# Two sums over a graph matrix with layer norm: the 74-row tail strip goes first and is multiplied unpacked in pass 1

### What is the reference?

```python
# N = 1354, D = 512, float32
def adjacent_mat(adj):
    adj = adj + eye(N)
    deg = sum(adj, axis=1)
    dinv = where(deg > 0, deg ** -0.5, 0)
    return dinv[:, None] * adj * dinv[None, :]

S = adjacent_mat((adj + adj.T) * 0.5)
y = (adj @ S) @ x
out = layernorm(x + y)          # over the 512 columns, eps 1e-5
```

### What does the change do?

The tail strip moves from the ninth place of the loads and the tenth of pass 1 to the first of both. Its rows come in two column chunks (704 and 650) of 64 and 10 rows each, instead of the three column chunks of the first full strip. In pass 1 it is multiplied in three terms from 74 rows (24 matmuls in place of 16 packed ones); its high part is scaled in two pieces, of 256 and 1098 columns. The copies that pack it are still made, and only pass 2 waits for them. The diagonal of the first strip lies in its second chunk, and is awaited before the second sum.

```diff
-    LOADS = [0, 1, 2, 3, 4, 5, 6, 7, T, 8, 9]
-    PASS1 = [0, 1, 2, 3, 4, 5, 6, 7, 8, T, 9]
+    LOADS = [T, 0, 1, 2, 3, 4, 5, 6, 7, 8, 9]
+    PASS1 = [T, 0, 1, 2, 3, 4, 5, 6, 7, 8, 9]
     PASS2 = [T, 0, 1, 2, 3, 4, 5, 6, 7, 8, 9]
...
     def chunks(d):
-        return ((0, 512), (512, SW), (SW, N)) if d == 0 else ((0, SW), (SW, N))
+        return ((0, 704), (704, N)) if d == 0 else ((0, SW), (SW, N))
...
+    T_PIECES = ((0, 256), (256, N))
...
             for c, (c0, c1) in enumerate(chunks(0)):
-                sp.dma_start(ring_strip(0, P, c0, c1), adj[0:P, c0:c1]).then_inc(ca_here[c], 16)
+                sp.dma_start(ring_strip(0, SPLIT, c0, c1), adj[T * P:T * P + SPLIT, c0:c1]).then_inc(ca_here[c], 16)
+                sp.dma_start(ring_own[SPLIT:TAIL, 0, c0:c1], adj[T * P + SPLIT:N, c0:c1]).then_inc(ca_here[c], 16)
...
             for c, (c0, c1) in enumerate(chunks(0)):
-                act.dma_start(AT[:, 0, c0:c1], adjt[0:P, c0:c1]).then_inc(ct_here[c], 16)
+                act.dma_start(AT[:SPLIT, T, c0:c1], adjt[T * P:T * P + SPLIT, c0:c1]).then_inc(ct_here[c], 16)
+                act.dma_start(AT[SPLIT:TAIL, T, c0:c1], adjt[T * P + SPLIT:N, c0:c1]).then_inc(ct_here[c], 16)
...
                 if d == 0:
-                    pool.wait_ge(ca_here[0], 16)
+                    pool.wait_ge(ca_here[1], 32)
...
                 if k == T:
-                    nc.scalar.activation(t_hi[:TAIL, :N], ring_strip(d, TAIL, 0, N), ACT.Copy,
-                                         scale=dinv[:TAIL, k:k + 1]).then_inc(t_hi_done, 1)
+                    for c0, c1 in T_PIECES:
+                        nc.scalar.activation(t_hi[:TAIL, c0:c1], ring_strip(d, TAIL, c0, c1), ACT.Copy,
+                                             scale=dinv[:TAIL, k:k + 1]).then_inc(t_hi_done, 1)
...
-                dve.wait_ge(diag_done, d + 1)
                 for c, (c0, c1) in enumerate(chunks(d)):
+
+                    if d > 0 or c == 1:
+                        dve.wait_ge(diag_done, d + 1)
...
             pe.wait_ge(consts, 1)
             warm_up(WARM)
-            pe.wait_ge(ct_here[0], 16)
+            pe.wait_ge(ct_here[0], 32)
             warm_up(WARM2)
...
             for n, k in enumerate(PASS1):
                 first, last = n == 0, n == NT - 1
                 if k == T:
-                    pe.wait_ge(zeroed, 4)
-                    pe.wait_ge(x_packed, 64)
-                    pe.wait_ge(t_packed, 32)
+
+                    pe.wait_ge(x_hi_done, 1)
                     for m in range(G1):
-                        ins = packed_product(bank[m][:, :], m * P, P, T, first, last)
+                        for j, (c0, c1) in enumerate(T_PIECES):
+                            if c0 == m * P:
+                                pe.wait_ge(t_hi_done, j + 1)
+                        nc.tensor.matmul(bank[m][:, :], t_hi[:TAIL, m * P:m * P + P], v_hi[:TAIL, T, :],
+                                         start=True, stop=False)
+                    pe.wait_ge(x_lo_done, 1)
+                    for m in range(G1):
+                        nc.tensor.matmul(bank[m][:, :], t_hi[:TAIL, m * P:m * P + P], v_lo[:TAIL, T, :],
+                                         start=False, stop=False)
+                    pe.wait_ge(t_lo_done, 1)
+                    for m in range(G1):
+                        ins = nc.tensor.matmul(bank[m][:, :], t_lo[:TAIL, m * P:m * P + P], v_hi[:TAIL, T, :],
+                                               start=False, stop=False)
                     ins.then_inc(p1_done, 1)
                     continue
...
+            pe.wait_ge(zeroed, 4)
+            pe.wait_ge(x_packed, 64)
+            pe.wait_ge(t_packed, 32)
             for n, k in enumerate(PASS2):
```

More of the change, by code:

```diff
@@ L60, in chunks @@
     def chunks(d):
-        return ((0, 512), (512, SW), (SW, N)) if d == 0 else ((0, SW), (SW, N))
+        return ((0, 704), (704, N)) if d == 0 else ((0, SW), (SW, N))
     def s_count(d):
-        return sum(len(chunks(j)) for j in range(d + 1))
+        return 2 * (d + 1)
+    T_PIECES = ((0, 256), (256, N))
     def hi_pieces(k):
@@ L107, in gcn_residual_layernorm_kernel @@
         ident2 = sb("ident2", [P, P])
-        sums = sb("sums", [P, NT, 3])
-        sum01 = sb("sum01", [P, 1])
+        sums = sb("sums", [P, NT, 2])
         deg = sb("deg", [P, NT])
@@ L122, in gcn_residual_layernorm_kernel @@
         at_here = [sem(f"at_here{d}") for d in range(NT)]
-        ca_here = [sem(f"ca_here{c}") for c in range(3)]
-        ct_here = [sem(f"ct_here{c}") for c in range(3)]
+        ca_here = [sem(f"ca_here{c}") for c in range(2)]
+        ct_here = [sem(f"ct_here{c}") for c in range(2)]
         x_here = [sem(f"x_here{e}") for e in range(NX)]
@@ L131, in gcn_residual_layernorm_kernel @@
         s_done = sem("s_done")
-        sum_done = sem("sum_done")
         deg_done = sem("deg_done")
@@ L176, in x_landed @@
         def x_landed(d):
-            return 16 * (d // NX + 1) + (16 if LOADS[d] == T else 0)
+            return 16 * (d // NX + 1) + (16 if d % NX == loaded(T) % NX else 0)
         def res_landed(i):
@@ L232, in _ @@
                     if j == T:
-                        sp.wait_ge(t_hi_done, 1)
+                        sp.wait_ge(t_hi_done, 2)
                         sp.wait_ge(t_lo_done, 1)
@@ L250, in pack_t @@
             def pack_t(n, done):
-                sp.wait_ge(t_hi_done, n)
+                sp.wait_ge(t_hi_done, n + 1)
                 sp.wait_ge(t_lo_done, n)
@@ L300, in _ @@
                 if d == 0:
-                    pool.wait_ge(ca_here[0], 16)
+                    pool.wait_ge(ca_here[1], 32)
                 else:
-                    pool.wait_ge(a_here[d], 16 if k < FULL else 32)
+                    pool.wait_ge(a_here[d], 16)
                 nc.gpsimd.tensor_tensor(ring_strip(d, p, c, c + p), ring_strip(d, p, c, c + p), ident2[:p, :p],
@@ L423, in form_s @@
                 p = rows(k)
-                dve.wait_ge(diag_done, d + 1)
                 for c, (c0, c1) in enumerate(chunks(d)):
+                    if d > 0 or c == 1:
+                        dve.wait_ge(diag_done, d + 1)
                     if d == 0:
-                        dve.wait_ge(ca_here[c], 16)
-                        dve.wait_ge(ct_here[c], 16)
-                    else:
-                        dve.wait_ge(a_here[d], 16 if k < FULL else 32)
-                        dve.wait_ge(at_here[d], 16 if k < FULL else 32)
+                        dve.wait_ge(ca_here[c], 32)
+                        dve.wait_ge(ct_here[c], 32)
+                    else:
+                        dve.wait_ge(a_here[d], 16)
+                        dve.wait_ge(at_here[d], 16)
                     dst = S2[:, k, :] if c0 == SW and k < FULL else ring_strip(d, p, c0, c1)
@@ L435, in form_s @@
                                                    accum_out=sums[:p, k, c:c + 1]).then_inc(s_done, 1)
[L436 to L439, removed]
             def degree(d):
@@ L444, in degree @@
                 dve.wait_ge(s_done, s_count(d))
[L445 to L450, removed]
+                nc.vector.tensor_scalar(deg[:p, k:k + 1], sums[:p, k, 0:1], sums[:p, k, 1:2], 0.5, ALU.add,
                                         ALU.mult).then_inc(deg_done, 1)
@@ L473, in w_low @@
                 if k == T:
-                    dve.wait_ge(t_hi_done, 1)
+                    dve.wait_ge(t_hi_done, 2)
                     nc.vector.scalar_tensor_tensor(t_lo[:TAIL, :N], ring_strip(d, TAIL, 0, N), dinv[:TAIL, k:k + 1],
@@ L546, in _ @@
             dve.wait_ge(p2_done, 1)
-            dve.wait_ge(t_hi_done, 2)
+            dve.wait_ge(t_hi_done, 3)
             nc.vector.tensor_tensor(t_lo[:TAIL, :N], AT[:TAIL, T, :], words(t_hi[:TAIL, :N]),
```

### Where does the old version spend its time?

One profiled execution on the slowest core, in us unless ns is written; L12 is line 12 of the kernel. 1 busy time (PEld: TensorE's weight loads), 2 busy tenths in 40 slices (PEclk: granted clock), 3 DMA queues, 4 the chain that ended last, 5 costly groups with the idle time before them and its releaser, 6 DMA issues.

```text
span 175.8 us, 2136 instructions
## 1 busy us (share of the span) xinstructions
PE 167.8 (95%) x780; PEld 139.2 (79%) x780; DVE 104.5 (59%) x208; ACT 50.9 (29%) x70; POOL 22.7 (13%) x40
## 2 busy tenths in 40 slices
PE   6979999999999999999999999999999999999970
PEld 6968888888888887777788888888888888888970
DVE  6688997967998538184154637436364363541532
ACT  2144444324443356372171122112211122110000
POOL 1123423412441000000000101011010110100101
PEclk9999999999999999999999999999999999999996
DMA  5999999999943900012011022211312111101011
GB/s 176 405 415 413 410 404 413 401 181 319 406 122 74 297 0 2 0 35 60 0 37 34 0 75 82 85 60 60 119 50 75 60 35 60 60 4 60 2 57 35
DMA packets 8898, 24.53 MB, mean 140 GB/s; under 512 B 1162, under 2 KB 1418, under 8 KB 8888
## 3 DMA queue, kind: packets, MB, share of 16 engines
q1 hardware_dynamic: 8436, 23.68, 39.1%
q10 hardware_dynamic: 452, 0.71, 1.2%
HBM read 20.21 MB, written 2.77 MB: 131 GB/s over the span
## 4 chain that ended last, share of the span: by engine, by line
PE 87%; issue 4%; DMA 3%; DVE 2%; POOL 1%; ACTq 0%; POOLq 0%; ACT 0%; DVEq 0%
PE bank L582 18%; PE bank L580 18%; PE bank L581 18%; PE bank L619 9%; PE bank L624 9%; PE bank L629 9%; DMA AT<-in_adjt 3%; PE bank L587 3%; PE bank L586 3%; ACTq L352 0%; DVE stats L512 0%; DVE xs L509 0%; POOLq L82 0%; POOL power L307 0%; POOL rstd L312 0%
## 5 line engine op out<-in xcount | busy, mean ns | idle before, releaser
L581 PE MATMUL bank<-u_lo,w_hi 128*128 128x512 f32 (+1 forms) x96 | 35.6, 371 | 0.0
L582 PE MATMUL bank<-u_hi,w_lo 128*128 128x512 f32 (+1 forms) x96 | 35.6, 371 | 0.0
L580 PE MATMUL bank<-u_hi,w_hi 128*128 128x512 f32 (+1 forms) x96 | 35.6, 371 | 0.0
L386 ACT ACTIVATE w_hi<-AT 128x640 fp32r<-128x640 f32 (+1 forms) x22 | 15.7, 718 | 51.1 <-PE bank L587 28.3
L509 DVE TENSOR_TENSOR xs<-bank,xs 128x512 f32<-128x512 f32 (+1 forms) x12 | 7.8, 646 | 28.4 <-PE bank L587 28.4
L582 PE MATMUL bank<-v_hi,w_lo 128*128 128x512 f32 (+2 forms) x62 | 23.8, 383 | 0.0
L580 PE MATMUL bank<-v_hi,w_hi 128*128 128x512 f32 (+2 forms) x62 | 23.8, 383 | 0.0
L581 PE MATMUL bank<-v_lo,w_hi 128*128 128x512 f32 (+2 forms) x62 | 23.8, 383 | 0.0
L504 DVE TENSOR_TENSOR w_lo<-AT,w_hi 128x640 fp32r<-128x640 f32 (+1 forms) x22 | 17.4, 793 | 5.3 <-ACT w_hi L386 5.1
L312 POOL TENSOR_TENSOR rstd<-veps,mhalf 128x1 f32<-128x1 f32 (+1 forms) x11 | 6.0, 550 | 111.9 <-DVE veps L524 111.9
L580 PEld LDWEIGHTS bank<-u_hi,w_hi 128*128 128x128 f32 (+1 forms) x96 | 17.3, 181 | 3.2
(11 more groups left out here) (54 smaller groups left out, 179.6 us busy)
## 6 DMA issues: line engine op xcount, KB each, us to landing
AT<-in_adjt SPq DMA_DIRECT2D x9, 677.0 KB, 17.3
xs<-in_x SPq DMA_DIRECT2D x20, 256.0 KB, 5.5
ring_early<-in_adj SPq DMA_DIRECT2D x7, 677.0 KB, 17.1
out<-xs SPq DMA_DIRECT2D x10, 256.0 KB, 2.0
ring_own<-in_adj SPq DMA_DIRECT2D x2, 677.0 KB, 12.0
ring_own<-in_adj SPq DMA_DIRECT2D x2, 256.0 KB, 4.0
AT<-in_adjt ACTq DMA_DIRECT2D x2, 256.0 KB, 4.2
t_hi<-t_hi SPq DMA_DIRECT2D x2, 253.9 KB
```

The source lines that it names most:

```text
L386: nc.scalar.activation(at_part(w_hi, i, h, m), at_source(i, h, m), ACT.Copy).then_inc(h_hi_done, 1)
L580: nc.tensor.matmul(dst, hi, v_high, start=first, stop=False)
L581: nc.tensor.matmul(dst, hi, v_low, start=False, stop=False)
L582: return nc.tensor.matmul(dst, lo, v_high, start=False, stop=last)
```

### How fast was the old version?

| | before |
|---|---|
| median of 3 runs | 177.36 us (177.35 to 177.49) |
| the profiled execution | 177.6 us, span 175.8 us |
| granted TensorE clock, mean | 0.992 |
| TensorE busy | 167.8 us, 95% of the span |
| VectorE busy | 104.5 us, 59% |
| ScalarE busy | 50.9 us, 29% |
| GpSimd busy | 22.7 us, 13% |
| chain that ended last | TensorE 87%, issue 4%, DMA 3%, VectorE 2% |
| DMA rate in the first three slices of 4.4 us | 176, 405, 415 GB/s |

### Faster or slower?

Change in run time: +1.8%.

| | before | after |
|---|---|---|
| median | 177.36 us (4 runs) | 182.98 us (4 runs, 180.72 to 187.09; two more took 185.17 and 180.05) |
| ratio where the clock stayed high | | 1.0176 (95% interval 1.0147 to 1.0205) |
| the profiled execution | 177.6 us, span 175.8 us | 185.18 us, span 183.4 us |
| granted TensorE clock of the profiled execution | 0.992 | 0.963 |

The account below looks back on a forecast made before the run. TensorE, busy for 95% of the span, was taken to bound the kernel. 1.71 us of added matmuls less 0.75 us won at the start gave 0.96 us more, 178.3 us; range 177.8 to 179.1 us.

Parts of the forecast that it names:

- The added matmuls: Tail strip in pass 1: three unpacked terms take 5.44 us where sixteen packed matmuls took 3.73 us, 1.71 us more.
- The earlier landing: Start: first degree waits for 0.80 MB instead of 1.39 MB, landing at about 5.4 us, not 7.5 us; 0.75 us won.
- the gap of 1.17 us before the first product: TensorE's start: warm-up holds it until 8.70 us, so only the gap to 9.87 us can be won.
- a stall of 0.4 us: Start: second scaled piece, 1098 columns on ScalarE, ends near 9.7 us and stalls TensorE after two matmuls, about 0.4 us.
- the tail's low part: VectorE, 1.62 us ahead of the next strip's sum, which ends near its need at 14.6 us; 0.1 us may go.
- The rest of the start: After landing: diagonal about 0.5 us, second sum 0.85 us, 1.2 us to first scaled piece, ready at about 8.4 us.
- The way back: Start: strip ready at 8.1 us, both pieces in time, warm-up ended half a microsecond sooner would give 177.3 us.

### Why the prediction had the direction right and the size wrong

The main cause of the outcome is this: the change adds 1.8 us of TensorE work and wins nothing at the start, because 74 rows take as long to load as 128. It loses 1.0 to 1.5 us there, because the diagonal, a longer last sum and the second scaled piece now stand behind the landing. And in three of six runs TensorE's clock fell after the idle time before the first product and, with products of 74 rows, stayed down for ten microseconds, which cost 4.8 us more.

**The added matmuls: right.** The forecast was 1.71 us for 24 unpacked products in place of 16 packed ones. With the tail left in its old place and only unpacked, the kernel took 179.31 us for 177.53 us, 1.78 us more.

**The earlier landing: wrong, and the first step that failed.** I worked out from 0.80 MB and the page's rates that the tail would land at 5.4 us, and took 0.75 us off the time for an earlier start. It landed at about 7.3 us, and its last sum started at 7.66 us, where the full strip's had started at 7.54 us. From 3.5 to 6.5 us the core moved 208 GB/s with the tail and 391 GB/s with the full strip, with the DMA engines busy all the time in both. When 128 rows were loaded in place of the tail's 64 and 10, the rate was 405 GB/s, the last sum started at 7.39 us for 8.14 us, and the time fell from 180.80 to 180.16 us (both with a longer warm-up). The page of the kernel before had shown the low rate, in the ninth slice (181 GB/s between slices of 401 and 319), where it loaded its tail. I took the rates of the full strips for a strip that was not full. The working had two slips beside that: 0.59 MB less at 405 GB/s is 1.5 us, which gives 6.0 us and not 5.4 us, and the gap of 1.17 us before the first product less a stall of 0.4 us and 0.1 us for the tail's low part is 0.67 us and not 0.75 us. They are small against the miss.

The Trainium skill, SBUF — State Buffer, section "Door 1: The DMA port swizzle", states that partitions 0 to 63 reach 8 of 16 ports, and gives about 218 GB/s as their limit and 436 GB/s for all 128. By that rule 64 rows move at half rate, and the trace agrees: 191 GB/s in the old place of the tail, 208 GB/s at the start, 391 to 405 GB/s for full strips. The runs don't tell the 64-row transfer's share from that of the 10-row one beside it, and loading 128 rows also took half as many transfers.

**The rest of the start: right in kind.** The second sum of 650 columns took 0.83 us (forecast 0.85, where 0.50 us for 330 columns in proportion would be 0.98), the way from the sum to the first scaled piece 1.2 us as forecast, and the second piece held TensorE after two matmuls: 0.56 us, where I had counted 0.4 us. The 0.1 us for the tail's low part was not seen: TensorE had no wait behind the second piece. But all this now came after a strip that had landed no earlier, so instead of 0.75 us won, time was lost. In the profiled execution the first product stood at 10.31 us for 9.87 us, 0.44 us later, and with the second piece 1.0 us went. With a longer warm-up, which kept the clock up, the changed kernel took 180.80 us, 1.49 us more than with unpacking alone; its trace has the first product 1.05 us later than the trace with unpacking alone, and 0.56 us of the second piece's wait.

**The clock: not in the sum at all.** In the profiled execution the granted clock is 0.50 (1.2 GHz for 2.4) from about 12.9 to 23.1 us. Eight matmuls took 3.41 us there for 1.81 us, so 4.8 of the 10.2 us were lost. Three of six runs took 185.17 to 187.09 us at a mean clock of 0.956 to 0.963, one of them the profiled one; the other three took 180.05 to 180.78 us at 0.997 or 0.998. I had read only that TensorE had nothing to do until the strip was ready, and had put no price on idle time. What the engine did before the clock fell: it waited 1.43 us for the strip, did two products, waited for the second piece, and did 1.6 us of products. With the warm-up 0.9 us longer (8.25 us for 7.32) and 0.98 us idle the clock fell in none of four runs, nor in the four with 128 rows loaded and 0.49 us idle; with less warm-up and 3.60 us idle all six took 185.52 to 187.16 us. The kernel with 3.60 us idle and those with 0.98 and 0.49 us also differ in the work done before the idle time, so the runs don't separate the two.

**Why it stays down.** Idle time is not enough: the kernel before with 3.15 us idle took 177.25 to 179.15 us. The rows of the products that follow decide how long the fall lasts. When the same 24 products of the changed kernel read 128 rows, 54 of them zero, the time went from 186.75 to 182.37 us (with less warm-up in both), and the clock was back at about 15.5 us, where it had been back at about 25.5 us. When the first full strip of the kernel before, with 3.1 us idle, was multiplied on 74 rows, its time rose to 183.48 us, and the clock stayed at 0.50 from 9 to 22 us. In the old place of the tail, after uninterrupted work, the clock stayed at 1.00 through its 74-row products, from 59 to 64.5 us.

The Trainium skill, TensorE: Matmul & The Clock Gate, Part 1, states that the low clock, 1.2 GHz, is the default and that activity releases it to 2.4 GHz. The trace agrees on the two levels (0.50 and 1.00) and on the fall after idle time. But TensorE was busy without a gap from 13.0 to 22.5 us and the clock still read 0.50, so here a busy engine in the profile did not by itself bring the clock back.

**The way back.** I named as the strongest way to the other side a strip ready at 8.1 us and a warm-up cut short. The strip was ready, by its first piece, at about 10.2 us, so nothing of the kind was near.

What stays open: why the clock fell in three runs of the changed kernel and not in the other three, of which there is no trace; and why the strip landed 0.5 us later in the trace with the longer warm-up than in that of the changed kernel, whose own runs with the clock up lie between 180.05 and 180.78 us.

### What carries over to other kernels?

Estimate a transfer from a stretch of the trace that moved the same shape: a strip of 74 rows took as long as one of 128 here, so a small strip put first brings no earlier start. Before an idle stretch grows or moves, look at the granted clock behind it, and let full-height products follow it: a wait of about 3.1 us cost at most 1.8 us ahead of a full strip and 4.9 to 6.6 us ahead of the same strip cut to 74 rows (177.25 to 179.15 us and 182.30 to 184.00 us, for 177.40 us). Time such a change in several runs, for one run at 180 us and one at 187 us can come from the same kernel.

### What did the runs show of the hardware that I had not expected?

- Busy DMA engines did not mean a high rate: at a share of 0.90 to 1.07 they moved 191 to 208 GB/s with 64 and 10 rows, and 391 to 405 GB/s with 128.
- TensorE's clock stayed at 0.50 through 10.6 us of back-to-back products of 74 rows (9.75 to 20.33 us). With 128 rows read it was at 0.50 only from about 12.2 to 15.5 us, though the added rows were zero.
- The kernel before may not be free of this either: 2 of its 41 runs beside the experiments took 179.42 and 179.44 us at a mean clock of 0.983 and 0.984, the others 177.17 to 177.72 us at 0.991 or more. There is no trace of the two.
- Six warm-up records less did not end the warm-up sooner: 44 records took 7.14 us and 38 took 7.18 us, while 28 took 5.07 us. So the records did not keep one pace, although the granted clock reads 1.00 from the start: the view of stretches of the kernel before counts 6 of them from 4.5 to 5.5 us and 11 from 6.5 to 7.5 us, both at 1.00. In the first microseconds that row does not show the pace of the products.
